# A recurrent layer with mixed adapters on eight cores: the opening in common code for both kinds of core, and rows and weights on one queue

**Profiler page.** One profiled execution on the slowest core, in us unless ns is written; L12 is line 12 of the kernel. 1 busy time (PEld: TensorE's weight loads), 2 busy tenths in 40 slices (PEclk: granted clock), 3 DMA queues, 4 the chain that ended last, 5 costly groups with the idle time before them and its releaser, 6 DMA issues.

```text
span 389.4 us, 6376 instructions; the slowest of 8 cores (385.9 to 389.4 us)
## 1 busy us (share of the span) xinstructions
PE 372.9 (96%) x1918; PEld 171.9 (44%) x1918; DVE 254.5 (65%) x428; ACT 131.8 (34%) x180; POOL 66.4 (17%) x131
## 2 busy tenths in 40 slices
PE   2699899999999999999999999999999999999996
PEld 0374344444444444444444444444444444444443
DVE  2457788778778778777877887667666633444334
ACT  1432554543443443444235333332222322211221
POOL 1542324123223222222122121101000000000000
PEclk9989999999999999999999999999999999999999
DMA  4999999959879859979658507893900155455522
GB/s 120 234 170 224 218 230 255 236 122 189 151 171 203 178 108 215 190 133 196 124 106 161 114 1 136 168 244 103 197 21 0 55 145 157 148 146 163 149 95 85
DMA packets 32150, 59.01 MB, mean 152 GB/s; under 512 B 17904, under 2 KB 18160, under 8 KB 29808
## 3 DMA queue, kind: packets, MB, share of 16 engines
q0 software_dynamic: 4320, 25.17, 36.5%
q1 hardware_dynamic: 11664, 29.37, 23.6%
q10 hardware_dynamic: 16128, 4.03, 7.6%
HBM read 73.50 MB, written 6.29 MB: 205 GB/s over the span
## 4 chain that ended last, share of the span: by engine, by line
PE 86%; DMA 8%; DVE 2%; POOL 1%; issue 1%; ACT 1%; DVEq 0%; POOLq 0%; ACTq 0%; SPq 0%
PE pv L292 35%; PE pk L292 25%; PE pk L390 11%; PE pr L292 11%; DMA w_kvr<-w 4%; DMA xbuf<-x 3%; PE pm L305 2%; DMA outr<-x 2%; PE pt L286 1%; DVE s_st L420 1%; ACT xn L563 1%; POOL s_rstd L694 1%; POOL s_nmr L697 0%; DVE y_sb L545 0%; POOL s_vep L691 0%
## 5 line engine op out<-in xcount | busy, mean ns | idle before, releaser
L292 PE MATMUL pk<-xnt,w_kvr 128*128 128x512 bf16 (+1 forms) x528 | 121.9, 374 | 4.2 <-DMA w_kvr<-w 4.1
L292 PE MATMUL pv<-xnt,w_kvr 128*128 128x512 bf16 (+1 forms) x528 | 122.2, 375 | 0.0
L484 DVE TENSOR_TENSOR_SCAN y_sb<-s_dec,carry,kv_sb 128x512 f32<-128x512 f32 x64 | 82.2, 1285 | 5.1
L292 PEld LDWEIGHTS pk<-xnt,w_kvr 128*128 128x128 bf16 x528 | 49.9, 98 | 64.9 <-issue 12.5
L292 PEld LDWEIGHTS pv<-xnt,w_kvr 128*128 128x128 bf16 x528 | 52.0, 99 | 58.9
L477 DVE TENSOR_TENSOR kv_sb<-k_sb,pv 128x512 f32<-128x512 f32 x64 | 44.0, 687 | 41.2 <-PE pv L292 39.6
L594 ACT COPY k_sb<-pk 128x512 f32<-128x512 f32 x64 | 37.4, 585 | 76.9 <-PE pk L292 76.8
L390 PE MATMUL pk<-xnt,w_m 128*128 128x512 bf16 x192 | 45.4, 379 | 0.0
L292 PE MATMUL pr<-xnt,w_kvr 128*128 128x512 bf16 x192 | 45.4, 379 | 0.0
L292 PE MATMUL pv<-outr,w_o 128*128 128x512 bf16 (+1 forms) x192 | 44.5, 375 | 0.0
L626 ACT ACTIVATE k_sb<-pk,s_bias 128x512 f32<-128x512 f32 x24 | 16.5, 688 | 62.4 <-PE pk L390 62.4
(11 more groups left out here) (55 smaller groups left out, 187.5 us busy)
## 6 DMA issues: line engine op xcount, KB each, us to landing
wst<-wsel POOLq DMA_DIRECT2D x16, 1024.0 KB, 9.6
outr<-x SPq DMA_DIRECT2D x20, 512.0 KB, 7.6
w_kvr<-w POOLq DMA_DIRECT2D x12, 512.0 KB, 20.8
xbuf<-x SPq DMA_DIRECT2D x12, 512.0 KB, 8.9
xbuf<-xt SPq DMA_DIRECT2D x24, 256.0 KB, 3.5
yt<-kv_sb SPq DMA_DIRECT2D x12, 256.0 KB, 2.3
yt<-y_sb SPq DMA_DIRECT2D x11, 256.0 KB, 2.3
w_o<-wo POOLq DMA_DIRECT2D x2, 1024.0 KB, 13.6
```

The source lines that it names most:

```text
L292: mm = e.matmul(bank[:, lo:hi], weights[:, base + db * P: base + (db + 1) * P], moving[:, db * CH + lo: db * CH + hi], start=(db == 0), st ...
L484: e.tensor_tensor_scan(out=y_sb[n % 2][:, 1:1 + CH], data0=s_dec[:, eb:eb + 1].broadcast_to((P, CH)), data1=kv_sb[n % 2][:], initial=carry ...
```

**Timings so far.**

- time, median of 3 runs: 392.28 us
- the profiled execution: its time, the span of its slowest core (core 1): 391.0 us, 389.4 us
- spans of the odd cores 1, 3, 5, 7: 389.4, 387.7, 386.0, 387.9 us
- spans of the even cores 0, 2, 4, 6: 386.7, 387.2, 387.7, 385.9 us
- core 1: PE busy, DVE busy: 372.9 us (96%), 254.5 us (65%)
- core 1: PE busy between 0 and 10, 10 and 20, 20 and 60 us: 2.72, 6.86, 37.22 us
- core 1: PE busy between 60 and 100 us, 100 and 300 us: 40.00, 200.00 us
- core 0: PE busy between 0 and 10, 10 and 20, 20 and 60 us: 0.32, 8.63, 34.81 us
- granted clock between 10 and 20, 20 and 30 us: core 1: 0.93, 0.90; core 0: 1.00, 1.00
- DMA share between 0 and 10, 20 and 50 us: core 1: 0.43, 0.99 to 1.04; core 0: 0.70, 1.03

**Task.**

```python
xn = layernorm(x)                      # x: 4 x 4096 x 1024, float32
k, v = xn @ Wk.T, xn @ Wv.T            # all weights 1024 x 1024
r = sigmoid(xn @ Wr.T)
kv = k * v
# along the 4096 tokens: wkv = state + exp(time_first) * kv
#                        state = exp(-exp(time_decay)) * state + kv
s = (r * wkv) @ Wo.T
Wmix = sum(weights[k] * W[ids[k]])     # 8 of 32 adapters, 1024 x 1024 each
g = silu(xn @ Wmix.T + sum(weights[k] * b[ids[k]]))
out = x + s * g
```

**Patch.** The opening (the first four tiles, the first two blocks of weights and the constants) becomes code that both kinds of core run, and the branch to the kinds' own programs stands behind it. The core's number is read, and a hint for the later branch given, at the head of TensorE's, VectorE's, ScalarE's and GpSimd's programs; behind it stands a jump over 40 to 110 waits that no core executes. Rows 2 and 3 no longer wait for row 0; the tiles 4 to 8 are issued by GpSimd, between the weights, with other orders of weights for the two kinds. Chunks lie in other slots of `xnt`, VectorE takes the statistics of tiles 2 and 3 earlier and of some later tiles one or two slots later, a main chunk's tile 7 is transposed after the v product of its slot, and ScalarE's first exponential runs ahead of its wait for data.

```diff
+LEAD = 3
+POOL_ROWS = range(TPC, N_ROWS)
...
+PE_WORDS, DVE_WORDS, ACT_WORDS, POOL_WORDS = 110, 41, 40, 40
...
     def xnt_slot(self, c):
-        return c - self.n_warm if c >= self.n_warm else self.n_main + c % 2
+        return c if c < MAX_MAIN else c - self.n_main
 
     def tiles(self):
         return TPC * self.n_chunk
+
+    def stats_tiles(self, slot):
+
+        return [t for t in range(TPC, self.tiles())
+                if tr_slot(t) - self.near.get(t, LEAD) == slot]
 
...
     def rows_use(self, t):
+
+        if t in POOL_ROWS:
+            return 0
         return 1 if t < N_ROWS else 1 + self.rows_use(self.rows_before(t))
...
-FIRST = Half(0, 5, 2, 3, 6, KV[0:3] + R[0:1] + KV[3:4] + R[1:2] + KV[4:6] + R[2:3] + KV[6:8] + R[3:4],
-             [2, 4, 6, 7, 7], list(range(12, 38, 2)) + [44, 52, 60], [32, 36],
+FIRST = Half(0, 5, 2, {4: 2, 5: 2, 6: 2, 7: 2, 8: 1, 9: 2}, 6,
+             KV[0:2] + R[0:1] + KV[2:3] + R[1:2] + KV[3:5] + R[2:3] + KV[5:7] + R[3:4] + KV[7:8],
+             list(range(12, 38, 2)) + [44, 52, 60], [32, 36],
              [(m, ob) for m in range(3) for ob in range(NB)], first_rest())
-SECOND = Half(5, 3, 3, 3, 2, KV + R, [1, 2, 3, 4, 5],
+SECOND = Half(5, 3, 3, {7: 2, 8: 2}, 2, KV + R,
               [13, 17, 21, 25, 29, 33, 37, 40, 43, 46, 49, 51, 54, 57, 60, 62],
...
+    def tensor_opening(e):
...
+        rows = xnt[0]
+        e.wait_ge(v_warm, 1)
+        e.wait_ge(q_x[0], 16)
+        spin(8)
+        e.wait_ge(q_ident, 16)
+        transpose_tile(e, 0, head_bank[0], head_bank[0])
+        spin(3).then_inc(t_warm, 1)
+        transpose_tile(e, 1, head_bank[1], head_bank[1])
+        spin(3)
+        e.wait_ge(v_xnt, 2)
+        e.wait_ge(q_w[0], 16)
+        block_product(e, pk[0], w_kvr, 0, rows, 0, HC)
+        transpose_tile(e, 2, head_bank[2], head_bank[2])
+        block_product(e, pv[0], w_kvr, D, rows, 0, HC)
+        e.wait_ge(q_w[1], 16)
+        block_product(e, pk[1], w_kvr, W_POS, rows, 0, HC)
+        e.wait_ge(v_xnt, 1)
+        transpose_tile(e, 3, head_bank[3], last_head_bank)
+        block_product(e, pv[1], w_kvr, W_POS + D, rows, 0, HC)
+        e.wait_ge(a_head, 1)
+        e.wait_ge(v_xnt, TPC)
+        block_product(e, pk[0], w_kvr, 0, rows, HC, CH).then_inc(t_k, 1)
+        block_product(e, pv[0], w_kvr, D, rows, HC, CH).then_inc(t_v, 1)
+        block_product(e, pk[1], w_kvr, W_POS, rows, HC, CH).then_inc(t_k, 1)
+        block_product(e, pv[1], w_kvr, W_POS + D, rows, HC, CH).then_inc(t_v, 1)
...
-                    if n == LATE:
-                        transposes(LATE, pm[:].bitcast(BF16), pm[:].bitcast(BF16))
+                    if n == LATE and m < 0:
+                        transposes(LATE, pm[:].bitcast(BF16))
                     e.wait_ge(v_kv, n - 1)
                     product(pv[n % 2], w_kvr, kv * W_POS + D, rows).then_inc(t_v, 1)
+                    if n == LATE and m >= 0:
+                        transposes(LATE, pm[:].bitcast(BF16))
...
+    def vector_opening(e):
...
-        stats(0)
-        stats(1)
-        if half.n_warm:
-            keep_first(0)
-            stats(2)
-        else:
-            stats(2)
-            keep_first(0)
+        e.memset(wst[0][:, 0:CH], 0.0).then_inc(v_warm, 1)
+        e.memset(carry[:], 0.0).then_inc(v_zero, 1)
+        row_stats(e, FIRST, 0)
+        row_stats(e, FIRST, 1)
+        row_stats(e, FIRST, 2)
+        keep_first(0)
+        row_stats(e, FIRST, 3)
         keep_first(1)
-        stats(3)
         keep_first(2)
         keep_first(3)
...
-                t = tile_at(n + half.lead, half.tiles())
-                if t is not None:
-                    stats(t)
+                for t in half.stats_tiles(n):
...
+    def scalar_opening(e):
+        e.wait_ge(g_half, 1)
+        e.activation(s_warm[:], s_half[:], AF.Exp)
+        normalize_tile(e, FIRST, 0)
+        e.wait_ge(q_cst, 16)
+        e.activation(s_expd[:], s_cst[:, C_TDEC:C_TDEC + 8], AF.Exp).then_inc(a_expd, 1)
+        e.activation(s_eu[:], s_cst[:, C_TFIR:C_TFIR + 8], AF.Exp).then_inc(a_consts, 1)
+        for t in range(1, TPC):
+            normalize_tile(e, FIRST, t)
+        e.wait_ge(t_tr, TPC)
+        e.copy(transposed(FIRST, TPC - 1, 0, NB // 2),
+               head_bank[TPC - 1].rearrange("p (d t) -> p d t", t=P)[:, 0:NB // 2]
+               ).then_inc(a_head, 1)
+        e.wait_ge(v_neg, 1)
+        e.activation(s_dec[:], s_expd[:], AF.Exp).then_inc(a_consts, 1)
+
...
-                if n == LATE - 1:
-                    normalize(LATE)
+                if n == LATE - 1 and m < 0:
+                    normalize_tile(e, half, LATE)
...
-                if t is not None and t != LATE:
-                    normalize(t)
+                if t is not None and (t != LATE or m >= 0):
+                    normalize_tile(e, half, t)
...
     def load_rows(e, t, at):
-        e.dma_start(out=row_buf[at], in_=d_x[t * P:(t + 1) * P, :]).then_inc(q_x[at], 16)
+        e.dma_start(out=row_buf[at], in_=d_x[t * P:(t + 1) * P, :]).then_inc(
+            q_xg[t] if t in POOL_ROWS else q_x[at], 16)
+
+    def rows_landed(e, half, t):
+        if t in POOL_ROWS:
+            e.wait_ge(q_xg[t], 16)
+        else:
+            e.wait_ge(q_x[half.rows_at(t)], 16 * half.rows_use(t))
...
-        for t in range(TPC, half.tiles()):
+        rows_landed(e, half, N_ROWS - 1)
+        for t in range(N_ROWS, half.tiles()):
             before = half.rows_before(t)
-            if before is None:
-                e.wait_ge(q_w[half.x_after[t - TPC]], 16)
-            else:
-                e.wait_ge(a_norm, max(before, t - LOOKAHEAD) + 1)
-                e.wait_ge(q_x[half.rows_at(t)], 16 * half.rows_use(before))
+            e.wait_ge(a_norm, max(before, t - LOOKAHEAD) + 1)
+            rows_landed(e, half, before)
...
         load_w(e, 0)
         scale_and_shift(e, 0)
+        scale_and_shift(e, 1)
         load_w(e, 1)
-        scale_and_shift(e, 1)
         load_w(e, 2)
         scale_and_shift(e, 2)
+        scale_and_shift(e, 3)
+
+    def gpsimd_first_loads(e):
         load_w(e, 3)
-        scale_and_shift(e, 3)
-        for i in range(4, N_W):
+        load_w(e, 4)
+        load_w(e, 5)
+        load_rows(e, 4, 4)
+        load_w(e, 6)
+        load_rows(e, 5, 5)
+        load_w(e, 7)
+        load_w(e, 8)
+        load_rows(e, 6, 6)
+        load_w(e, 9)
+        load_rows(e, 7, 7)
+        load_w(e, 10)
+        load_w(e, 11)
+        load_rows(e, 8, 8)
...
+    def gpsimd_second_loads(e):
+        load_rows(e, 4, 4)
+        load_w(e, 3)
+        load_rows(e, 5, 5)
+        load_w(e, 4)
+        load_rows(e, 6, 6)
+        load_w(e, 5)
+        load_w(e, 6)
+        load_rows(e, 7, 7)
+        load_w(e, 7)
+        load_rows(e, 8, 8)
+        for i in range(NB, N_W):
             load_w(e, i)
 
...
+        if half is FIRST:
+            gpsimd_first_loads(e)
+        else:
+            gpsimd_second_loads(e)
...
+    def kind_ahead(e):
+        kind = e.to_reg(e.partition_id() % 2)
+        return kind, e.mark_branch_hint_location(kind)
+
+    def skip_words(e, kind, count):
+        with e.If_eq(kind, 2):
+            for _ in range(count):
+                e.wait_ge(v_warm, 1)
+
...
-    def either(e, program):
-        with e.If(e.partition_id() % 2 == 1):
+    def either(e, program, kind, ahead=None):
+        with e.If_ne(kind, 0):
+            if ahead is not None:
+                newest().branch_hint(ahead)
             end = e.mark_branch_hint_location()
...
-            either(e, tensor_program)
+            kind, ahead = kind_ahead(e)
+            skip_words(e, kind, PE_WORDS)
+            tensor_opening(e)
+            either(e, tensor_program, kind, ahead)
...
+            kind, ahead = kind_ahead(e)
+            e.dma_start(out=s_ident[:], in_=d_identb).then_inc(q_ident, 16)
             e.dma_start(out=s_cst[:], in_=d_cst).then_inc(q_cst, 16)
-            e.dma_start(out=s_ident[:], in_=d_identb).then_inc(q_ident, 16)
-            either(e, scalar_program)
+            skip_words(e, kind, ACT_WORDS)
+            scalar_opening(e)
+            either(e, scalar_program, kind, ahead)
...
-            load_rows(e, 0, 0)
-            load_rows(e, 1, 1)
-            e.wait_ge(q_x[0], 16)
-            load_rows(e, 2, 2)
-            load_rows(e, 3, 3)
-            either(e, sync_program)
+            for t in range(TPC):
+                load_rows(e, t, t)
...
+            kind, ahead = kind_ahead(e)
+            skip_words(e, kind, POOL_WORDS)
             gpsimd_opening(e)
-            either(e, gpsimd_program)
+            either(e, gpsimd_program, kind, ahead)
 
...
```

More of the change, by code:

```diff
@@ L38, with __init__ @@
 W_POS = 2 * D
+PE_WORDS, DVE_WORDS, ACT_WORDS, POOL_WORDS = 110, 41, 40, 40
 class Half:
-    def __init__(self, n_warm, n_main, transfers_from, lead, ring_from, weights, x_after, mix_slots,
+    def __init__(self, n_warm, n_main, transfers_from, near, ring_from, weights, mix_slots,
                  wo_slots, ahead, rest):
```

(113 more changed lines are left out.)

**Outcome.** Run time went up by 1.0%.

The changed kernel takes 395.28 us (median of 20 executions, from 393.03 us up), the kernel before 391.62 us in the same 20 rounds: the ratio is 1.0103, with an interval of 1.0081 to 1.0124. It is slower by about 4 us.

What follows compares the result with a forecast made beforehand. TensorE, busy without a gap from 60 us, was taken as the bound. Odd cores gain 3.5 us, even 3.4; the smaller counts: 392.28 - 3.4 + 0.3 is about 389.2 us, between 385.5 and 392.8 us.

Steps and rivals of the forecast that it cites:

- the 0.59 us wait of tile 7: TensorE's wait for tile 7 on the odd core, counted as won within 0.65 + 1.26 + 0.59 = 2.5 us.
- the opening gain about 1 us on odd cores: Odd core's first real product: of its 2.15 us wait for a weight block, about 1 us counted as won.
- 0.3 us for jump and branch: Loss taken off the gain for the jump at the head and the branch behind the opening: 0.3 us.
- its strongest objection: Moved branch's code still fetched late: even core's 2.4 us returns as TensorE stall near 28 us; 394.3 us, no chance given.
- not 2.4: Even core's TensorE start, held by VectorE's first memset, should match the odd one's: 9.68 - 7.28 = 2.4 us.
- TensorE is all but full from 60 us on: TensorE busy without a gap from 60 us, so only its losses before that can be won.
- The weight waits of the even cores: First chunk bound by weights, waits 1.74 and 1.07 us; sooner rows and new order return perhaps 1 us net.

**Why the prediction was wrong.**

It forecast a gain of about 3 us, to 389.2 us; the kernel became 4 us slower (395.28 us, ratio 1.0103 with 1.0081 to 1.0124). Three new waits caused it: for a row tile that is prepared a slot too late, for two small loads that are issued late, and for code behind the moved branch. Each went, or nearly so, when its cause was taken back; with all three taken back the ratio is 1.0013 (0.9974 to 1.0052), not to be told from the kernel before.

**Tile 7 of the odd cores, the step that failed first.** An odd core is the last in 15 of 16 executions. Its tile 7 is transposed between the k and the v product of slot 7. The change takes that tile's statistics after slot 5 instead of slot 4. On VectorE that is behind slot 5's product and scan; on core 7, after the change:

```profile
46.79 0.69 DVE L497 TENSOR_TENSOR kv_sb<-k_sb,pv 128x512 f32<-128x512 f32 x1
47.58 1.28 DVE L504 TENSOR_TENSOR_SCAN y_sb<-s_dec,carry,kv_sb 128x512 f32<-128x512 f32 x1
...
49.14 1.29 DVE L441 BATCH_NORM_STATS2 s_st<-xbuf 128x6 f32<-128x512 f32 x2
50.60 0.21 DVE L447 BATCH_NORM_AGGREGATE s_mv<-s_st 128x2 f32<-128x12 f32 x1 [0.17 <-DVE s_st L441]
...
52.15 1.22 POOL L726 TENSOR_SCALAR s_nmr<-s_mv,s_rstd 128x1 f32<-128x1 f32 x1 [0.18 <-POOL s_rstd L723]
...
53.52 1.24 ACT L581 ACTIVATE xn<-xbuf,s_nmr,s_rstd 128x1024 bf16<-128x1024 f32 x1 [5.15 <-POOL s_nmr L726]
```

VectorE does not wait for a DMA here: the row is there, the slot is late. From 49.14 us the chain of statistics, scaling and normalization takes until 54.76 us, and TensorE, at the end of its k product at 50.75 us, stands still for 4.16 us (1.41 us on this core before). With the statistics taken a slot sooner, the waits on the cores 1, 3, 5 and 7 were 0.77, 0, 0.39 and 0 us instead of 2.29, 3.70, 3.30 and 4.16, and the slowest odd core ended at 390.0 instead of 393.5 us. Done alone in the kernel before, the later slot raised the time by a ratio of 1.0047 (1.0025 to 1.0070). The prediction had booked the opposite: the 0.59 us wait of tile 7 was to vanish because the transfers come sooner. With the old slot the waits are indeed shorter than in the kernel before (0.59, 1.33, 2.20 and 1.41 us) on three of the four cores. What failed is that it priced the transfer and not the slot, though the diff names the slot. For the odd cores this is the largest of the three. In the kernel's own time it is not shown to be larger than the small loads: taken back alone it left a ratio of 1.0085, since the even cores then set the time, and the small loads taken back alone left 1.0072, with intervals that overlap.

**The small loads.** The prediction let the opening gain about 1 us on odd cores and never priced the read of the core's number ahead of ScalarE's two loads. The first of them went out at 3.4 to 6.0 us instead of 1.1 us, and at that moment the queues held four tiles of rows; on core 7 they landed after 10.8 and 12.8 us instead of 7.0 and 6.1. TensorE waited up to 4.1 us for the identity. With the loads back ahead of the read, the slowest odd core ended at 391.7 instead of 393.5 us and the ratio fell to 1.0072; with tile 7 repaired first, they took the slowest even core from 392.5 to 390.5 us. How much of the longer landing is the rows ahead of them and how much is the rest of the traffic was not separated. The Trainium skill (DMA: Bandwidth & Descriptors, Queues, rings and completion order) says that each DMA engine takes turns between its queues packet by packet, which fits loads that slow down and are not shut out; no run here isolates it.

**The branch.** The prediction gave 0.3 us for jump and branch, and named as its strongest objection that the even cores' late start would only come back as a stall at about 28 us. The stall came as that objection has it. On core 0 the start moved from 9.68 to 5.56 us, but the first product, held by the tiles and the identity, only from 17.57 to 16.18 us: 1.4 us won, not 2.4. The waits for weights (3.5 us in all) went, and so did one of 1.45 us for tile 3. Against that stand 4.6 us of stops without a visible wait, 4.23 of them behind the 13th r matmul; about 2.5 us at half clock behind it (from 33.76 to 37.17 us passed for a product that takes 1.73 us at the full clock, which is 1.7 us lost, and 0.6 and 0.2 us on its neighbours); and 0.5 us at half clock in the first product. 1.4 + 3.5 + 1.5 - 4.6 - 2.5 - 0.5 is -1.2 us. By its start times TensorE is 0.94 us behind, in the transposes of 61.53 us (62.47 us after) as in its last product (382.41 and 383.35 us); the other 1.1 of the 2.0 us by which this core's span grew lie behind that product. In the two kernels with the other two waits taken away, the branch at the head of TensorE's program again removed the stop on every even core and 1.8 us of the slowest one; the branch behind the opening but without hint and jump had its stop directly there, 5.9 to 6.4 us long. So the moved branch is the cause of the stop, and with hint and jump the longer part of it comes 13 matmuls later, 2.1 to 4.2 us long. The traces show the fetch: in each of these stops on an even core at least one 16 KB packet of instructions arrives (on core 0 from 30.05 to 31.03 us), and the stop ends 1.3 to 1.6 us after it. The Trainium skill (Runtime: NRT & Kernel Launch, Instruction fetch mechanics) says that a taken branch to code outside what is loaded must fetch it first; the packets in the stops agree with that.

**What was right.** TensorE is all but full from 60 us on in both kernels (at least 98.8 of the 100 us from 100 to 200 us on core 0). The weight waits of the even cores did shrink, from 2.1 to 5.5 us in all to none on three and 1.1 us on core 6. On the odd cores they were 4.1, 1.1, 0 and 3.9 us before and 1.7, 0.3, 2.1 and 0 us after, where the prediction had counted on core 1 alone. Even with all three new waits removed, no gain is left to show (1.0013): the even cores then start their first product at 19.6 to 22.4 us (17.6 to 18.5 before), and the odd cores wait 0.84 us for tile 8, whose statistics the change also takes a slot later. What that slot costs in the end, no run shows by itself.

**What to carry to other kernels.**

When a change moves where a tile is prepared, count the chain from its first operation to its use and set it against the consumer's time, not only the landing of its data. Read a wait that is booked as a gain on every core of its kind: the 0.59 us of core 1 were up to 2.20 us on the others. Before anything is put ahead of a small load, ask what waits for that load and what traffic it will then meet. A branch that is moved out of an idle opening does not lose its price: it is paid where the engine is busy, and TensorE pays again at the lower clock behind the stop.

**What the runs showed of the hardware.**

A branch on the core's number behind the opening stopped TensorE for 5.9 to 6.4 us on the even cores. With a hint some 20 us ahead and a short jump it stopped for 2.1 to 4.6 us, always behind the 13th matmul of the new code, and in most cases for another 0.3 to 2.1 us directly behind the branch. Ahead of the end of each of these stops, and of the late first matmul of the even cores in the kernel before, stands a packet of 16 KB in an instruction queue; it took 1.0 to 2.5 us, and TensorE went on 1.3 to 1.7 us after it had landed. After a stop of 4.23 us the granted clock was 0.66 over 10 us, with single products at the lower of the two levels (1.2 instead of 2.4 GHz). A load of 32 KB issued at 3.88 us, among four tiles of 0.5 MB, took 10.8 us to land.
